# Latent projections from tokens turned by the host, summed block by block of model columns; the first head pair's rotation and low parts on VectorE

### What is the reference?

```python
c_q = hidden_states @ w_q_down                    # 1024 x 512 by 512 x 192
q_nope = (c_q @ w_q_up_nope)...                   # 32 heads of 128
q_rope = (c_q @ w_q_up_rope)...                   # 32 heads of 64
c_kv = hidden_states @ w_kv_down                  # 512 x 64
k_rope = (hidden_states @ w_k_rope)[:, None]      # 512 x 64
q_rope = _apply_rope(q_rope, inv_freq, mscale)
k_rope = _apply_rope(k_rope, inv_freq, mscale)
...
scores = einsum('bhsr,btr->bhst', q_lat, c_kv) + einsum('bhsd,btd->bhst', q_rope, k_rope[:, 0])
...
x = _layernorm(x + out @ w_out)
```

### What does the change do?

The host hands over the tokens a second time, turned (`xT`), and the three down weights as one array (`latent_down`) in the layout that SBUF wants. The eight tiles of transposes are gone. The order of the loads is new: the weights, four blocks of turned tokens, the first pair's weights, the cosine and sine tables, and the plain tokens last. The low part of the down weights stays on VectorE, their high part goes to ScalarE. The projections run block by block: for each block of 128 model columns, 18 matmuls into six PSUM banks. For the first pair alone, rotation and low parts go from GpSimd to VectorE.

```diff
@@ stage_latent, SyncE
-                for n in range(2):
-                    sp.dma_start(keep.x[:, 4 * n:4 * n + 4, :], x[:, 4 * n:4 * n + 4, :]).then_inc(x_in[n], 16)
...
+                sp.dma_start(wd_f[:], io["latent_down"]).then_inc(wd_in, 16)
+                for k in range(DK):
+                    sp.dma_start(xT_f[:, k, :], io["xT"][:, k, :]).then_inc(xT_in[k], 16)
                 keep.pairs.load_q(sp, 0)
+                sp.dma_start(keep.cos, io["cos"]).then_inc(rope_in, 16)
+                sp.dma_start(keep.sin, io["sin"]).then_inc(rope_in, 16)
                 keep.pairs.load_o(sp, 0)
+                sp.dma_start(keep.x[:], io["x"].rearrange("b (j p) d -> p (b j) d", p=P)).then_inc(keep.x_in, 16)
@@ stage_latent, TensorE
+                for k in range(DK):
+                    pe.wait_ge(low, k + 2)
+                    for n in range(2):
+                        half = slice(n * BANK, (n + 1) * BANK)
+                        for t, (c, m) in enumerate(tiles):
+                            h, l = wd_h[:, k, c:c + m], wd_l[:, k, c:c + m]
+                            last = three(pe, pj[3 * n + t][0:m, :], [(h, xT_h[:, k, half]), (h, xT_l[:, k, half]), (l, xT_h[:, k, half])],
+                                         start=k == 0, stop=k == DK - 1)
+                            if k == DK - 1:
+                                last.then_inc(proj_ps, 1)
                 pe.wait_ge(const_ok, 6)
-                for j in range(ST):
...
-                    for k in range(DK):
-                        last = pe.transpose(tr[j % 2][:, k, :], keep.x[:, j, k * P:(k + 1) * P], keep.ident[:])
...
-                for n in range(2):
-                    pe.wait_ge(xTl_ok, 4 * n + 4)
...
-                        three(pe, pj[t][0:m, :], terms).then_inc(proj_ps, 1)
@@ stage_latent, ScalarE
+                act.wait_ge(wd_in, 16)
+                act.copy(wd_h[:], wd_f[:]).then_inc(high, 1)
+                for k in range(DK):
+                    act.wait_ge(xT_in[k], 16)
+                    act.copy(xT_h[:, k, :], xT_f[:, k, :]).then_inc(high, 1)
@@ stage_latent, VectorE
+                dve.wait_ge(high, 1)
+                dve.tensor_tensor(wd_l[:], wd_f[:], wd_h[:].bitcast(F32), ALU.subtract).then_inc(low, 1)
+                for k in range(DK):
+                    dve.wait_ge(high, k + 2)
+                    dve.tensor_tensor(xT_l[:, k, :], xT_f[:, k, :], xT_h[:, k, :].bitcast(F32), ALU.subtract).then_inc(low, 1)
+                dve.wait_ge(rope_in, 32)
@@ stage_mla, VectorE
+                def first_rope(k):
+                    half = slice(k * BANK, (k + 1) * BANK)
+                    dve.wait_ge(rope_sw[k], 64)
+                    dve.tensor_tensor(r_sw[:, half], r_sw[:, half], keep.sin[:, half], ALU.mult).then_inc(qrot, 1)
+                    dve.tensor_tensor(r_f[:, half], r_f[:, half], keep.cos[:, half], ALU.mult).then_inc(qrot, 1)
+                    dve.wait_ge(qrot, 2 * k + 2)
+                    dve.tensor_tensor(q_f[0][64:128, half], r_f[64:128, half], r_sw[64:128, half], ALU.add).then_inc(qadd, 1)
+                    dve.tensor_tensor(q_f[1][0:64, half], r_f[0:64, half], r_sw[0:64, half], ALU.add).then_inc(qadd, 1)
+                def first_lower(e):
+                    dve.wait_ge(qh_ok, e + 1)
+                    dve.tensor_tensor(q_l[0][e][:], q_f[e][:], q_h[0][e][:].bitcast(F32), ALU.subtract).then_inc(ql_ok, 1)
...
                     for n in range(NS):
                         run(-1, n, 1)
+                    for k in range(2):
+                        first_rope(k)
+                    for e in range(2):
+                        first_lower(e)
@@ stage_mla, GpSimd
+                        if isinstance(rnd, int) and rnd == -1 and kind in ("rope", "split_query"):
+                            continue
```

More of the change, by code:

```diff
@@ L118, in stage_latent @@
         WD = QL + 2 * 64
-        wd_f = al.sb("wd_f", [P, DK, WD])
+        xT_f, wd_f = al.sb("xT_f", [P, DK, S]), al.sb("wd_f", [P, DK, WD])
         wd_h = al.sb("wd_h", [P, DK, WD], F32R)
@@ L123, in stage_latent @@
         k_sw = al.sb("k_sw", [P, S])
-        tr = [al.ps(f"tr{i}", [P, DK, P]) for i in range(2)]
-        pj = [al.ps(f"pj{i}", [P, BANK]) for i in range(3)]
+        pj = [al.ps(f"pj{i}", [P, BANK]) for i in range(6)]
         pc = al.ps("pc", [P, ST, KVL])
-        x_in, wd_in = [keep.x_in, al.sem("a_x_in1")], al.sem("a_wd_in")
-        const_ok, xT_ps, xTh_ok, xTl_ok = (al.sem(n) for n in ("a_const", "a_xT_ps", "a_xTh", "a_xTl"))
-        wdh_ok, wdl_ok = al.sem("a_wdh"), al.sem("a_wdl")
+        xT_in, wd_in, rope_in = [al.sem(f"a_xT_in{k}") for k in range(DK)], al.sem("a_wd_in"), al.sem("a_rope_in")
+        const_ok, high, low = (al.sem(n) for n in ("a_const", "a_high", "a_low"))
         proj_ps, act_ev, dve_ev = al.sem("a_proj"), al.sem("a_act_ev"), al.sem("a_dve_ev")
-        kf_ok, kh_ok = al.sem("a_kf"), al.sem("a_kh")
+        kf_ok = al.sem("a_kf")
         ckv_ps, done = al.sem("a_ckv_ps"), al.sem("a_done")
@@ L139, in _ @@
             def _(sp):
-                x = io["x"].rearrange("b (j p) d -> p (b j) d", p=P)
-                for n in range(2):
-                    sp.dma_start(keep.x[:, 4 * n:4 * n + 4, :], x[:, 4 * n:4 * n + 4, :]).then_inc(x_in[n], 16)
[L143 to L149, removed]
+                sp.dma_start(wd_f[:], io["latent_down"]).then_inc(wd_in, 16)
+                for k in range(DK):
+                    sp.dma_start(xT_f[:, k, :], io["xT"][:, k, :]).then_inc(xT_in[k], 16)
                 keep.pairs.load_q(sp, 0)
+                sp.dma_start(keep.cos, io["cos"]).then_inc(rope_in, 16)
+                sp.dma_start(keep.sin, io["sin"]).then_inc(rope_in, 16)
                 keep.pairs.load_o(sp, 0)
+                sp.dma_start(keep.x[:], io["x"].rearrange("b (j p) d -> p (b j) d", p=P)).then_inc(keep.x_in, 16)
             @block.gpsimd
@@ L167, in _ @@
             def _(pe):
-                pe.wait_ge(const_ok, 6)
-                for j in range(ST):
-                    pe.wait_ge(x_in[j // 4], 16)
-                    if j >= 2:
-                        pe.wait_ge(xTl_ok, j - 1)
-                    for k in range(DK):
-                        last = pe.transpose(tr[j % 2][:, k, :], keep.x[:, j, k * P:(k + 1) * P], keep.ident[:])
-                    last.then_inc(xT_ps, 1)
-                pe.wait_ge(wdl_ok, 1)
-                for n in range(2):
-                    pe.wait_ge(xTl_ok, 4 * n + 4)
[L179 to L187, removed]
-                        three(pe, pj[t][0:m, :], terms).then_inc(proj_ps, 1)
+                for k in range(DK):
[8 more added lines that the diff above has]
+                                last.then_inc(proj_ps, 1)
+                pe.wait_ge(const_ok, 6)
                 pe.wait_ge(act_ev, 5)
@@ L195, in _ @@
             def _(act):
-                for j in range(ST):
-                    act.wait_ge(xT_ps, j + 1)
-                    act.copy(xT_h[:, :, j * P:(j + 1) * P], tr[j % 2][:]).then_inc(xTh_ok, 1)
+                act.wait_ge(wd_in, 16)
[3 more added lines that the diff above has]
+                    act.copy(xT_h[:, k, :], xT_f[:, k, :]).then_inc(high, 1)
                 for n in range(2):
@@ L201, in _ @@
                     act.wait_ge(proj_ps, 3 * n + 1)
-                    act.copy(k_f[0:64, half], pj[0][0:64, :]).then_inc(act_ev, 1)
+                    act.copy(k_f[0:64, half], pj[3 * n][0:64, :]).then_inc(act_ev, 1)
                     act.wait_ge(proj_ps, 3 * n + 2)
-                    act.copy(keep.cqa_h[:, half], pj[1][:]).then_inc(act_ev, 1)
+                    act.copy(keep.cqa_h[:, half], pj[3 * n + 1][:]).then_inc(act_ev, 1)
                     act.wait_ge(proj_ps, 3 * n + 3)
-                    act.copy(keep.cqb_hh[64:128, half], pj[2][0:64, :]).then_inc(done, 1)
-                    act.copy(keep.cqb_hh[0:64, half], pj[2][0:64, :]).then_inc(act_ev, 1)
+                    act.copy(keep.cqb_hh[64:128, half], pj[3 * n + 2][0:64, :]).then_inc(done, 1)
+                    act.copy(keep.cqb_hh[0:64, half], pj[3 * n + 2][0:64, :]).then_inc(act_ev, 1)
                     act.wait_ge(act_ev, 4 * n + 1)
@@ L227, in _ @@
                     dve.wait_ge(proj_ps, 3 * n + 1)
-                    dve.tensor_tensor(k_f[rope, half], pj[0][rope, :], keep.cos[rope, half], ALU.mult).then_inc(dve_ev, 1)
+                    dve.tensor_tensor(k_f[rope, half], pj[3 * n][rope, :], keep.cos[rope, half], ALU.mult).then_inc(dve_ev, 1)
                     for to, at in SWAPS:
-                        dve.scalar_tensor_tensor(out=k_sw[to, half], in0=pj[0][at, :], scalar=-1.0, in1=keep.sin[at, half],
+                        dve.scalar_tensor_tensor(out=k_sw[to, half], in0=pj[3 * n][at, :], scalar=-1.0, in1=keep.sin[at, half],
                                                  op0=ALU.mult, op1=ALU.mult).then_inc(dve_ev, 1)
@@ L234, in _ @@
                     dve.wait_ge(act_ev, 4 * n + 2)
```

(11 more changed lines are left out.)

### Where does the old version spend its time?

One profiled execution on the slowest core, in us unless ns is written; L12 is line 12 of the kernel. 1 busy time (PEld: TensorE's weight loads), 2 busy tenths in 40 slices (PEclk: granted clock), 3 DMA queues, 4 the chain that ended last, 5 costly groups with the idle time before them and its releaser, 6 DMA issues. The chain is left out here.

```text
span 1603.1 us, 25066 instructions
## 1 busy us (share of the span) xinstructions
PE 1452.5 (91%) x8832; PEld 1009.4 (63%) x8832; DVE 908.2 (57%) x1375; ACT 795.0 (50%) x1723; POOL 500.1 (31%) x413
## 2 busy tenths in 40 slices
PE   5499999999999999999858974789899899999996
PEld 4367667666776676667636862445455437888885
DVE  4145445455554554555556864666666506867976
ACT  2366555655665555666513310355566555433343
POOL 0444433334444333344034440000000004444442
PEclk9699999999999999999969995699999969999999
DMA  3244544444445434443540028033343205000000
GB/s 119 48 48 48 51 35 46 47 40 40 44 47 50 35 46 48 38 39 37 81 90 1 1 30 117 12 55 54 55 55 55 87 1 223 0 1 0 1 27 27
DMA packets 46614, 75.37 MB, mean 47 GB/s; under 512 B 18640, under 2 KB 24912, under 8 KB 45392
## 3 DMA queue, kind: packets, MB, share of 16 engines
q1 hardware_dynamic: 45376, 70.04, 31.2%
q0 software_dynamic: 1168, 4.39, 2.1%
HBM read 41.82 MB, written 2.10 MB: 27 GB/s over the span
## 5 line engine op out<-in xcount | busy, mean ns | idle before, releaser
L674 DVE TENSOR_REDUCE nmax<-sc 128x1 f32<-128x128 f32 (+7 forms) x256 | 192.5, 752 | 181.8 <-PE sc L462 181.8
L1491 ACT ACTIVATE l_probs<-l_banks 128x512 f32<-128x512 f32 (+3 forms) x384 | 165.8, 495 | 157.3 <-PE l_banks L1434 122.5
L605 ACT COPY pt<-tb 128x512 f32<-128x512 f32 (+3 forms) x256 | 129.3, 505 | 201.4 <-PE tb L476 199.8
L1520 DVE TENSOR_REDUCE pm<-l_sm 128x2 f32<-128x1024 f32 (+1 forms) x192 | 176.0, 955 | 93.2 <-PE l_sm L1405 51.3
L597 ACT ACTIVATE probs<-sc,nmax 128x128 f32<-128x128 f32 (+7 forms) x256 | 190.6, 745 | 56.6 <-DVE nmax L674 56.4
L476 PE MATMUL tb<-ident,probs 128*128 128x128 f32 x1152 | 174.2, 276 | 2.0 <-ACT pt L605 1.1
L78 PE MATMUL sc<-k_h,q_h 128*128 128x512 f32 (+3 forms) x384 | 144.7, 377 | 22.1 <-POOL q_l L745 14.5
L1405 PE MATMUL l_sm<-kT,qT 64*128 64x512 f32 (+3 forms) x384 | 112.8, 463 | 46.8 <-DMA kT<-late 24.3
L1430 PE MATMUL l_banks<-qT,kT 64*128 64x512 f32 (+3 forms) x384 | 137.5, 461 | 14.6 <-DMA qT<-mT 11.3
L500 PE MATMUL mb<-pt,ckv 128*64 128x512 f32 (+3 forms) x768 | 137.7, 494 | 0.1
L78 PE MATMUL sc<-k_l,q_h 128*128 128x512 f32 (+3 forms) x384 | 133.7, 348 | 0.0
(11 more groups left out here) (266 smaller groups left out, 3125.6 us busy)
## 6 DMA issues: line engine op xcount, KB each, us to landing
gated_late<-in_gated SPq DMA_DIRECT2D x11, 768.0 KB, 14.4
wout<-in_w_out SPq DMA_DIRECT2D x16, 512.0 KB, 7.1
late<-late SPq DMA_DIRECT2D x128, 64.0 KB, 2.0
rb<-rT SPq DMA_DIRECT2D x64, 128.0 KB, 8.8
qT<-late SPq DMA_DIRECT2D x96, 64.0 KB, 4.3
nope_t<-in_nope_by_dim SPq DMA_DIRECT2D x16, 192.0 KB, 5.6
kT<-late SPq DMA_DIRECT2D x48, 64.0 KB, 3.6
kT<-stage SPq DMA_DIRECT2D x48, 64.0 KB, 2.9
```

The costliest lines, as they stand in the source:

```text
L605: act.copy(pt[i // 4][:, e, j0:j0 + nb, (i % 4) * P:(i % 4 + 1) * P], tb[TB[g]][:, 0:nb, :]).then_inc(pt_act, 1)
L674: dve.tensor_reduce(nmax[:, n % 4:n % 4 + 1], sc[n % 2][:, 0:(n // 2 + 1) * P], AX.X, ALU.max, negate=True).then_inc(negmax, 1)
L1491: act.activation(probs[(NC * g + c) % RING][:, h, 0:w], banks[:, (E_STEPS * g + n) % SLOTS, 0:w], ACT.Exp).then_inc(exped, 1)
L1520: dve.tensor_reduce(pm[g % 2][:, 2 * s:2 * s + 2, i, half], slot(("m", g, n))[:, :, 0:w], AX.X, ALU.max, negate=True).then_inc(freed, 1)
```

### How fast was the old version?

| what | value |
|---|---|
| median of 3 runs | 1611.9 us (1610.43 to 1612.72) |
| the profiled execution | 1604.95 us, its span 1603.1 us |
| PE busy | 1452.5 us (91%) |
| DVE busy | 908.2 us (57%) |
| ACT busy | 795.0 us (50%) |
| POOL busy | 500.1 us (31%) |
| mean granted TensorE clock | 0.943 |

### What happened to the run time?

Change in run time: -1.3%.

| | before | after |
|---|---|---|
| median, first set (4 runs each) | 1612.31 us (1610.43 to 1614.37) | 1590.63 us (1587.95 to 1597.85) |
| median, second set (26 and 6 runs) | 1610.07 us (1603.76 to 1618.21) | 1594.12 us (1587.84 to 1603.87) |
| the profiled execution, its span | 1604.95 us, 1603.1 us | 1592.39 us, 1589.7 us |

The ratio of after to before is 0.9872 in the first set (95% interval 0.9836 to 0.9909) and 0.9905 in the second (0.9868 to 0.9942). The change makes the kernel faster. How much stands less firm: the medians fell by 21.7 us and 16.0 us, the spans of the two profiled executions by 13.4 us.

The account below looks back on a forecast made before the run. The prediction took the first 71 us, a single chain ahead of a nearly always busy TensorE, to bound the gain: 1611.9 - 9 (projections) - 6.5 (rotation) = 1596.4 us, 1591 to 1601.5 us 8 times in 10.

Parts of the forecast that it names:

- the way: First 71 us, one chain of loads, splits, projections and first pair's queries: what the chain loses, the kernel should lose.
- the sum: Whole kernel: 1611.9 us less 9 us for the projections' stage and 6.5 us for the rotation gives 1596.4 us.
- the rotation: First pair's rotation and low parts on VectorE: rotation about 6 us instead of 10.4, second score 6.5 us earlier.
- Projections: Projections' stage: first matmul at about 9.5 us instead of 23.78, stage end near 36 us instead of 44.96, 9 us gained.
- The 13.7 us: Projections' stage: the time by which the prediction said TensorE starts earlier, set against the 9 us gained.
- The taking-out: End of projections: six outputs complete from about 24.5 us; VectorE's sixteen operations, about 11.5 us, no longer under matmuls.
- The other side: Longer TensorE idle ahead of the queries and new timing cost a lower-clock slice, about 20 us: 1616 us; chance of slower 0.03.

### Why was the prediction right on the way and the sum, and where its steps failed?

**The cause.** The kernel is faster because its first 73 us, a chain of loads, projections and first queries that all later work waits for, became a chain of 57 us. The second score of the first pair starts at 57.16 us in place of 73.22, 16.06 us earlier, and the 725.4 us of pairs behind it are as long as before. The 16.06 us are 9.23 us from an earlier end of the projections' stage (44.96 to 35.73 us; 8.73 us with this part of the change alone), 7.63 us from the first pair's rotation and low parts on VectorE (measured with that part alone), less 0.80 us. The 9.23 us are two steps that gain and one that costs. With the new order of the loads and their waits alone put into the kernel before, transposes and all, the stage ended at 38.40 us, 6.56 us earlier. With the transposes gone as well, but each output tile still summed in one go, it ended at 31.78 us, another 6.62 us earlier. Summing by blocks then gave 3.95 us back. In three traces with the changed projections the stage ended at 35.34 to 36.23 us, so a step is known to about half a microsecond.

**The sum.** The prediction took 9 us for the stage and 6.5 us for the rotation off the 1611.9 us and gave 1596.4 us, 1591 to 1601.5. Over 6 runs the changed kernel has 1594.12 us against 1610.07 us, a gain of 16.0; the first four runs gave 1590.63 us, 0.4 us under the range. Direction, path and size of the gain were right, the size in part by luck: the rotation was under-sized by 1.1 us, a loss of 0.8 us was missing, and the two nearly cancel. What carried the first median out of the range was the draw of executions, for which the prediction has no term. Single executions of the kernel before lie between 1603.6 and 1618.2 us, and of the changed one between 1587.8 and 1603.9 us. In the eight traces the ALiBi stage, which no kernel here changes, lasted 346.3 to 357.7 us at a granted clock of 0.87 down to 0.82, and two traces of the same changed kernel gave 349.8 and 346.3 us. That the change shortens a later stage was tested and found nowhere: pairs of 725.3 to 725.9 us in all traces but two, which had 726.7 and 727.4 us and each more time at half clock.

**Projections: the size right, the reading of the kernel before incomplete.** The prediction said that the transposes and their splits hold the projections until 23.78 us. They do so only in part. VectorE's first split waited for five loads, the cosine and sine tables the last, until 13.93 us, and its program had the split of the weights ahead of the tokens' low parts; so TensorE, with two turned tiles in its two buffers, stood still for 8.71 us. Weights first and a wait for them alone moved that split to 4.80 us, the first projection matmul to 17.66 us and the end of the stage by 6.56 us; the rest of the way, from 17.66 to 8.81 us, goes with the transposes. The reverse run, no transposes but the old order and wait, with sums by blocks, ended the stage only 1.29 us earlier than before. The 9 us were not luck: they came from the chain of the new kernel (first matmul at 9.5 us, some 4 us at the slow spacing, last one ended near 28, stage ended near 36; measured 8.81, 4.8, 27.82 and 35.73 us) and the measured end of the old stage, and the wait that was overlooked does not enter them. The 13.7 us beside them in the prediction are those by which the last matmul ends earlier (41.7 to 28 us), not those by which TensorE starts earlier.

**The taking-out: right.** The prediction said that summing by blocks brings all six outputs in the last block, from about 24.5 us, and that VectorE's sixteen operations then no longer lie under matmuls. VectorE began at 24.48 us and ended 11.25 us later, the last projection matmul having started at 27.43 us. With the tiles summed one after the other, and all else as changed, VectorE began at 14.64 us and the stage ended at 31.78 us, 3.95 us earlier still. The order by blocks is thus the part of the change that costs.

**The rotation: under-sized.** Predicted were 6.5 us, from about 6 us for the eight operations, since the second half's swap would land late, and 1.35 us for a low part. VectorE ran the eight back to back, 48.16 to 53.53 us, with no wait for the second swap, which had landed by the time the first half was done, at 0.69 us each against GpSimd's 1.26, and a low part took 1.18 us against 2.38: together 7.63 us. The Trainium skill, in "GPSIMD Engine Reference", section 3.1, "Elementwise — side-by-side cycle accounting", gives GpSimd as 1.96 times slower than VectorE for a float32 add of two tensors with N = 2048. The rows here agree, with 1.8 for 512 columns and 2.0 for 1024.

**A term that was missing: 0.80 us.** Behind the end of the stage TensorE makes the first pair's weights in eight matmuls. In the kernel before it did so at a granted clock of 0.98 and in the changed one at 0.50 (1.2 GHz), after 6.70 us without work in place of 2.92. ScalarE's first copy of the result starts 1.65 us behind the end of the stage before and 2.46 us after, which is the whole difference. The way from the end of the stage to the second score is 28.26 us with the rotation on GpSimd behind the old projections and 29.06 behind the new, 20.63 and 21.43 us with it on VectorE: 0.80 us each time. The length of the idle time alone does not explain the clock: with whole tiles in turn it was 2.93 us, and the clock 0.52.

**The other side** was a further slice at the lower clock from the new timing, 20 us. Nothing of that size followed the change: the mean granted clock of single executions lies between 0.930 and 0.944 for 26 of the kernel before and between 0.928 and 0.943 for 10 of the changed one.

### What carries over to other kernels?

Before the work ahead of a stage is taken out, ask what its first instruction waited for. Here one wait counted five loads where the instruction needed three, and engine order passed it on to TensorE. Putting the weights first earned 6.6 us with all the work left in, and taking the transposes out earned another 6.6 us once the weights came first; under the old wait, and with the sums by blocks, taking them out earned 1.3 us. Summing block by block starts the sums early and ends them all at once; where the taking-out is the longer chain, whole tiles in turn let it lie under matmuls. And a gain in a stretch of its own is best read at a fixed mark behind it (here the second score) in both traces, since whole times of this kernel spread by 14 us.

### What did the runs show of the hardware?

The granted clock cannot be told from the length of TensorE's idle time alone. In three kernels that still turn the tokens on TensorE, the engine stood idle for 2.92 us ahead of the first pair's weights and went on at 0.98 (the kernel before), 1.00 (rotation on VectorE) and 0.85 (weights loaded first); in the changed kernel with whole tiles in turn it stood idle for 2.93 us and went on at 0.52. What decided between them is open. The Trainium skill, in "TensorE: Matmul & The Clock Gate", Part 1, says that how many matmuls run at the slow clock at the start of a kernel is different from run to run for the same kernel. The two traces of the changed kernel show the like in a later stage, ALiBi: 349.8 us at 0.85 and 346.3 us at 0.87, with the same 2,700 matmuls.

The pairs begin at 0.50 in all eight traces, after the idle time ahead of the first scores. Later, where TensorE is busy for 99% of the time, two of the eight have a further stretch of 3.4 us at half clock (0.53 and 0.50). It follows a wait of TensorE for ScalarE, 2.01 and 2.05 us long, that ends about 698 us into the pairs; the other six traces have the same wait, 2.03 to 2.10 us, and go on at full clock. In those two the pairs are 1.3 and 2.0 us longer, of which about 0.5 and 1.0 us were already lost ahead of that wait: the slow start of the pairs lasted 8.9 and 9.6 us there, 7.1 to 7.9 us in the others. Why the clock fell in two and not in six was not tried.
